# Interleaving weight folding and the first group's preparation at the start of a cross-attention and expert-layer kernel

### What does this kernel compute?

```python
kv_c = kv @ W_kvc
q_c = q @ W_dq
q_nope = (q_c @ W_uq)          # 16 heads x 128
q_rope = _rope(q_c @ W_qr)     # 16 heads x 64
k_nope = kv_c @ W_uk
v = kv_c @ W_uv
k_rope = _rope(kv_c @ W_kr)
scores = (q_nope . k_nope + q_rope . k_rope) * scale
scores = where(in the window, scores, NEG)
attn = softmax(scores)
out = (attn @ v).reshape(b, lq, H * HD) @ W_o
...
x = x + attention(layernorm(x), ctx_2048, ...)
x = x + experts(layernorm(x), ...)
```

### What was edited?

The first group's preparation and the folding become one program, `PRO_NAMES`, over six banks instead of three. The constants, the first rows, the first context (into the x2 tiles, read from there by `context_first`) and the small weights are loaded first, then the weights of the scores' folding, and last W_uv and W_o. The raw weights for the folding lie where `Bo_hi` and `Bo_lo`, the folded output weights, will be written, so W_o no longer waits for a buffer. The folding is cut in two: `fold_up` (the `wa` products) is interleaved with the preparation, `fold_out` (the `wb` products) mostly comes after it. The turned weights are copied out of their banks by VectorE and ScalarE in turns (three tiles of 128 columns a head), and the values' weights by ScalarE, four heads at a time. GpSimd issues the stores of spare rows and the filling of the lists later. The loop over the groups and the expert layer are unchanged.

```diff
-PRO_NAMES = """x0 x1 qc c0 qr00 c1 qr01 qt00 kv qt01 qr10 kvc qr11 qt10 krt qt11 qa0 qa1 qa2 qa3 qa4 qa5
-    qa6 qa7""".split()
+PRO_NAMES = """c0 c1 x0 x1 kv qc kvc qr00 qr01 wa0 krt wa1 qt00 qr10 wa2 qt01 qr11 wa3 qt10 wa4 wa5 qt11 qa0
+    wa6 wa7 qa1 wa8 wa9 qa2 wa10 wa11 qa3 wa12 wa13 qa4 wa14 wa15 qa5 wb0 wb1 qa6 wb2 wb3 qa7 wb4 wb5 wb6 wb7
+    wb8 wb9 wb10 wb11 wb12 wb13 wb14 wb15""".split()
+PRO_SPLITS = """wkvc c0 c1 wdq x0 x1 kv qc kvc wqr0 wqr1 wa0 krt wa1 qt00 wa2 qt01 wa3 qt10 wa4 wa5 qt11 qa0
+    wa6 wa7 qa1 wa8 wa9 qa2 wa10 wa11 qa3 wa12 wa13 qa4 wa14 wa15 qa5 wb0 wb1 qa6 wb2 wb3 qa7 wb4 wb5 wb6 wb7
+    wb8 wb9 wb10 wb11 wb12 wb13 wb14 wb15""".split()
 LAST_NAMES = [n for n in BODY_NAMES if n[:2] in OWN_KINDS]
 
 TURN_AT = {n[:2] + n[3]: i % 3 for i, n in enumerate(n for n in BODY_NAMES if n[:3] in ("pt0", "pv0"))}
 
 
-TURN_NAMES = [f"wt{h}" for h in range(H)]
-SETUP_NAMES = [f"{a}{h}" for h in range(H) for a in ("wa", "wb")]
...
-U_SETUP = Units(SETUP_NAMES)
-U_PRO = Units(PRO_NAMES, U_SETUP)
+U_PRO = Units(PRO_NAMES, banks=(2, 3, 4, 5, 6, 7))
 U_BODY = Units(BODY_NAMES, U_PRO, G - 1)
 U_LAST = Units(LAST_NAMES, U_BODY)
-H_SMALL = 12
-WSPLITS = ["wdq", "wkvc", "wqr0", "wqr1"]
-H_SETUP = Splits(split_names(SETUP_NAMES[:2 * H_SMALL]) + WSPLITS + split_names(SETUP_NAMES[2 * H_SMALL:]))
-H_PRO = Splits(split_names(PRO_NAMES), H_SETUP)
+H_PRO = Splits(PRO_SPLITS)
...
+        uk_r, uq0_r, uq1_r, uv_r = (sb(f"{n}_r", [P, H * HD], F32) for n in ("uk", "uq0", "uq1", "uv"))
+        wo_r = sb("wo_r", [P, H, D], F32)
+        folds.close()
...
+        cT_hi, cT_lo = q_abs[2][:, 0], q_abs[2][:, 1]
...
+        x2 = [sb(f"x2{s}", [P, D], F32) for s in range(GB)]
+        raw = ExitStack()
+        sb = maker(raw)
+        wdq_r = sb("wdq_r", [P, DC, 2 * P], F32)
+        wkvc_r = sb("wkvc_r", [P, DC, KVC], F32)
+        wqr0_r = sb("wqr0_r", [P, H * R], F32)
+        wqr1_r = sb("wqr1_r", [P, H * R], F32)
+        qs_i = sb("qs_i", [P, B], I32)
+        tri_r = sb("tri_r", [P, P], F32)
+        wT = [sb(f"wT{i}", [P, 3, P], F32) for i in range(2)]
+        wvT = [sb(f"wvT{i}", [P, HQ, P], F32) for i in range(2)]
+        zrow = sb("zrow", [P, D], F32)
+        raw.close()
...
             sp.dma_start(cst[:, :], consts).then_inc(w_cst, 16)
+            sp.dma_start(xin[:, :, :], x[0:GB].rearrange("b p d -> p b d")).then_inc(x_in, 16)
+            for s in range(GB):
+                sp.dma_start(x2[s][:, :], ctx[s]).then_inc(ctx0_in, 16)
+            sp.dma_start(wkvc_r[:, :, :], W_kvc.rearrange("(c p) n -> p c n", p=P)).then_inc(w_kvc, 16)
+            load_down()
+            load_small()
             load_up(0)
-            load_out(0)
-            load_up(1)
-            load_out(1)
-            load_up(2)
-            load_out(2)
-            load_up(3)
-            load_small()
-            load_out(3)
-            sp.dma_start(xin[:, :, :], x[0:GB].rearrange("b p d -> p b d")).then_inc(x_in, 16)
+            load_rope()
+            for i in range(1, NQ):
+                load_up(i)
+            for i in range(NQ):
+                load_out(i)
...
-            for k in (5, 6, 7):
-                sp.wait_ge(drained[k], U_SETUP.end[k])
-
+
+            wait_filled(sp, U_PRO, "c1", 0)
             sp.wait_ge(spare_st, 16)
             for s in range(2):
                 sp.wait_ge(y_added[s], 16)
             load_residual(0, 0)
             load_residual(0, 1)
             load_rows(1)
-            load_context(U_PRO, 0, 0)
...
-            def fold_turn(h):
+            def up_turn(h):
 
                 if h % HQ == 0:
-                    pe.wait_ge(w_fold[h // HQ], 16 * N_FOLD)
+                    pe.wait_ge(w_up[h // HQ], 16 * N_UP)
                 o = wait_free(pe, U_TURN, f"wt{h}", 0)
                 cols = slice(h * HD, (h + 1) * HD)
-                for j, w in enumerate((uk_r, uq0_r, uq1_r, uv_r)):
+                for j, w in enumerate((uk_r, uq0_r, uq1_r)):
                     ins = pe.transpose(o[:, j * P:(j + 1) * P], w[:, cols], ident)
                 fill(U_TURN, f"wt{h}", ins)
 
-            def fold(h):
+            def fold_up(h):
 
                 wait_drained(pe, U_TURN, f"wt{h}", 0)
                 t = wT[h % 2]
-                o = wait_free(pe, U_SETUP, f"wa{h}", 0)
+                o = wait_free(pe, U_PRO, f"wa{h}", 0)
                 pe.matmul(o[:, 0:P], t[:, 1, :], t[:, 0, :], start=True, stop=True)
-                fill(U_SETUP, f"wa{h}", pe.matmul(o[:, P:2 * P], t[:, 2, :], t[:, 0, :], start=True, stop=True))
+                fill(U_PRO, f"wa{h}", pe.matmul(o[:, P:2 * P], t[:, 2, :], t[:, 0, :], start=True, stop=True))
+
+            def values_turn(i):
+
+                pe.wait_ge(w_uv[i], 16)
+                o = wait_free(pe, U_TURN, f"wu{i}", 0)
+                for j in range(HQ):
+                    h = i * HQ + j
+                    ins = pe.transpose(o[:, j * P:(j + 1) * P], uv_r[:, h * HD:(h + 1) * HD], ident)
+                fill(U_TURN, f"wu{i}", ins)
+
+            def fold_out(h):
+
                 if h % HQ == 0:
+                    wait_drained(pe, U_TURN, f"wu{h // HQ}", 0)
                     pe.wait_ge(w_o[h // HQ], 16)
-                o = wait_free(pe, U_SETUP, f"wb{h}", 0)
-                fill(U_SETUP, f"wb{h}", pe.matmul(o[:, :], t[:, 3, :], wo_r[h // HQ % 3][:, h % 4, :],
-                                                  start=True, stop=True))
+                o = wait_free(pe, U_PRO, f"wb{h}", 0)
+                fill(U_PRO, f"wb{h}", pe.matmul(o[:, :], wvT[h // HQ % 2][:, h % HQ, :], wo_r[:, h, :],
+                                                start=True, stop=True))
...
+            def context_first(name):
+
+                pe.wait_ge(ctx0_in, 16 * GB)
+                o = wait_free(pe, U_PRO, name, 0)
+                i = int(name[1])
+                for c in range(2):
+                    for s in range(GB):
+                        ins = pe.transpose(o[:, (c * GB + s) * P:(c * GB + s + 1) * P],
+                                           x2[s][:, (2 * i + c) * P:(2 * i + c + 1) * P], ident)
+                fill(U_PRO, name, ins)
...
             u = U_PRO
+            pe.wait_ge(w_cst, 16)
+            context_first("c0")
+            context_first("c1")
             rows(u, 0, 0, "x0")
             rows(u, 0, 0, "x1")
+            latents(u, 0, cT_hi, cT_lo)
             queries(u, 0)
-            context(u, 0, 0, "c0")
+            pe.wait_ge(w_small, 16 * N_SMALL)
+            keys(u, 0)
+            up_turn(0)
+
+            pe.wait_ge(rope_split, 2)
             rotary(u, 0, 0, 0)
-            context(u, 0, 0, "c1")
+            up_turn(1)
             rotary(u, 0, 0, 1)
+            fold_up(0)
+            keys_turn(u, 0, 0)
+            up_turn(2)
+            fold_up(1)
             rotary_turn(u, 0, 0, 0, 0)
-            latents(u, 0)
+            rotary(u, 0, 1, 0)
+            up_turn(3)
+            fold_up(2)
             rotary_turn(u, 0, 0, 0, 1)
-            rotary(u, 0, 1, 0)
-            keys(u, 0)
             rotary(u, 0, 1, 1)
+            up_turn(4)
+            fold_up(3)
             rotary_turn(u, 0, 0, 1, 0)
-            keys_turn(u, 0, 0)
+            up_turn(5)
+            fold_up(4)
+            up_turn(6)
+            fold_up(5)
             rotary_turn(u, 0, 0, 1, 1)
-            for i in range(H // 2):
+            absorbed(u, 0, 0)
+            for i in range(1, 6):
+                for h in (2 * i + 4, 2 * i + 5):
+                    if h + 1 < H:
+                        up_turn(h + 1)
+                    fold_up(h)
                 absorbed(u, 0, i)
+            values_turn(0)
+            fold_out(0)
+            fold_out(1)
+            absorbed(u, 0, 6)
+            fold_out(2)
+            values_turn(1)
+            fold_out(3)
+            absorbed(u, 0, 7)
+            for h in range(HQ, H):
+                if h % HQ == 2 and h + 2 < H:
+                    values_turn(h // HQ + 1)
+                fold_out(h)
+            pe.wait_ge(consts_ready, 3)
             pe.wait_ge(kz_ready, 2)
...
+            def up_turned(h):
+                o = wait_filled(act, U_TURN, f"wt{h}", 0)
+
+                if h >= 2:
+                    wait_filled(act, U_PRO, f"wa{h - 2}", 0)
+                act.activation(flat(wT[h % 2][:, :, :]), o[:, 0:3 * P], ACT.Copy)\
+                    .then_inc(drained[bank_of(U_TURN, f"wt{h}")], 1)
+
+            def folded_up(h):
+                o = wait_filled(act, U_PRO, f"wa{h}", 0)
+                act.activation(A0_hi[:, h, :], o[:, 0:P], ACT.Copy)
+                act.activation(A1_st[:, h, :], o[:, P:2 * P], ACT.Copy).then_inc(hi_done, 1)
+
+            def values_turned(i):
+                o = wait_filled(act, U_TURN, f"wu{i}", 0)
+
+                if i >= 2:
+                    wait_filled(act, U_PRO, f"wb{HQ * (i - 2) + HQ - 1}", 0)
+                act.activation(flat(wvT[i % 2][:, :, :]), o[:, :], ACT.Copy)\
```

(221 more changed lines are left out.)

28 lines of the change are left out of this document (20 added, 8 removed).

### What did one profiled run look like?

The page is one execution under the profiler, slowest core; times in us unless marked ns, Lnnn a source line. Parts: engine busy times, 40 slices in busy tenths (PEclk is TensorE's granted clock), DMA queues, the critical chain, the costliest instruction groups (busy, mean ns, idle before and its releaser), DMA issues. The chain is left out here.

```text
span 1731.5 us, 33460 instructions
## 1 busy us (share of the span) xinstructions
PE 1608.9 (93%) x9912; PEld 1404.0 (81%) x9913; DVE 1181.5 (68%) x2496; ACT 754.0 (44%) x2033; POOL 490.0 (28%) x655
## 2 busy tenths in 40 slices
PE   6799999999999999999999999999984999999993
PEld 4698988989898898989889898988973777778873
DVE  6556777767677776767777676777765765556652
ACT  4243535435353543535354453535442544444441
POOL 1101121212112121211212121121202655566653
PEclk9879999999999999999999999999996999999997
DMA  9101010011101001110100110010305655556554
GB/s 276 37 25 37 25 36 30 30 42 42 36 24 36 30 30 42 42 36 24 36 30 30 42 42 35 26 36 18 103 25 173 174 98 99 95 100 112 101 99 71
DMA packets 59719, 105.34 MB, mean 61 GB/s; under 512 B 8880, under 2 KB 18352, under 8 KB 59696
## 3 DMA queue, kind: packets, MB, share of 16 engines
q0 software_dynamic: 18928, 39.66, 12.8%
q1 hardware_dynamic: 40768, 65.40, 11.2%
HBM read 68.53 MB, written 36.50 MB: 61 GB/s over the span
## 5 line engine op out<-in xcount | busy, mean ns | idle before, releaser
L1015 ACT ACTIVATE probs<-probs,negmax 128x128 f32<-128x128 f32 x512 | 198.7, 391 | 91.8 <-DVE negmax L1251 91.8
L999 ACT ACTIVATE tT_hi<-bank 128x512 fp32r<-128x512 f32 x256 | 150.7, 595 | 190.6 <-PE bank L764 148.0
L1757 POOL TENSOR_TENSOR rotc<-rotc,rots 128x256 f32<-128x256 f32 x64 | 47.4, 740 | 603.8 <-DVE rots L1290 603.8
L999 ACT ACTIVATE q_abs<-bank 128x512 fp32r<-128x512 f32 x192 | 114.7, 598 | 208.5 <-PE bank L695 121.6
L1208 DVE TENSOR_TENSOR tT_lo<-bank,tT_hi 128x512 fp32r<-128x512 f32 x256 | 174.6, 687 | 44.7 <-ACT tT_hi L999 44.0
L606 PE MATMUL bank<-Bo_hi,tT_hi 128*128 128x512 f32 x512 | 204.4, 399 | 0.2 <-DVE tT_lo L1208 0.2
L608 PE MATMUL bank<-Bo_hi,tT_lo 128*128 128x512 f32 x512 | 202.0, 395 | 0.0
L607 PE MATMUL bank<-Bo_lo,tT_hi 128*128 128x512 f32 x512 | 201.8, 394 | 0.0
L1208 DVE TENSOR_TENSOR q_abs<-bank,q_abs 128x512 fp32r<-128x512 f32 x192 | 129.6, 688 | 71.3 <-ACT q_abs L999 68.0
L1850 POOL DMA_INDIRECT rows_out<-ysb,ids x72 | 131.0, 1819 | 84.8 <-issue 55.7
L1690 DVE TENSOR_SCALAR ysb<-bank,listed 128x512 f32<-128x512 f32 x72 | 54.0, 751 | 140.5 <-DMA rows_out<-ysb,ids 139.5
(11 more groups left out here) (246 smaller groups left out, 4547.8 us busy)
## 6 DMA issues: line engine op xcount, KB each, us to landing
xin<-x SPq DMA_DIRECT2D x16, 512.0 KB, 4.1
x<-x SPq DMA_DIRECT2D x32, 256.0 KB, 2.7
xn<-ctx SPq DMA_DIRECT2D x16, 512.0 KB, 3.4
rows_out<-x SPq DMA_DIRECT2D x32, 256.0 KB, 2.0
xn_rows<-xn SPq DMA_DIRECT2D x32, 256.0 KB, 2.0
wi<-L_ffn_wi SPq DMA_DIRECT2D x16, 512.0 KB
wo_r<-L_xattn_W_o SPq DMA_DIRECT2D x4, 1024.0 KB, 10.1
wos<-L_ffn_wo SPq DMA_DIRECT2D x8, 512.0 KB, 5.9
```

What stands on the lines that cost most here:

```text
L999: act.activation(dst, o[:, n0:n1], ACT.Copy).then_inc(hi_done, 1)
L1015: ins = act.activation(probs[:, h, :], probs[:, h, :], ACT.Exp, bias=negmax[:, h:h + 1], accum_out=rowsum[:, h:h + 1])
L1757: pool.tensor_tensor(c_[:, :, 0:h], c_[:, :, 0:h], s_[:, :, h:R], ALU.subtract).then_inc(rot_done, 1)
```

### What were the times without the change?

| what | value |
|---|---|
| time, median of 3 | 1733.12 us (1721.61 to 1734.57) |
| the profiled execution's own time | 1733.29 us |
| its span in the trace | 1731.5 us |
| PE (TensorE) busy | 1608.9 us, 93% |
| DVE (VectorE) busy | 1181.5 us, 68% |
| ACT (ScalarE) busy | 754.0 us, 44% |
| POOL (GpSimd) busy | 490.0 us, 28% |
| mean granted TensorE clock | 0.969 |

### What was predicted before the run?

Only the stretch before the loop was to count, bounded by PE: start at 6 us, 60 us of work, about 7 us of holes, loop near 73. With 18 us there and 3 us of clock, 1733 - 21 = 1712 us, range 1699 to 1725.

### Faster or slower?

The edit saved 1.0% of the run time.

The changed kernel takes 1711.01 us (median of 13 runs, 1707.31 to 1722.73); the kernel before, run beside it, 1732.20 us (13 runs, 1720.24 to 1736.95). The ratio is 0.9896, with a 95% interval of 0.9869 to 0.9923; it is that of the means (1713.58 and 1731.54 us, 18.0 apart), while the medians are 21.2 apart. The profiled execution took 1707.94 us, with a span of 1706.2 us.

The account below looks back on a forecast made before the run.

Parts of the forecast that it names:

- nothing behind the loop's start changes but the clock: Behind the first score matmul at 91.3 us the program is the same; time moves with that start, plus the clock.
- interleaving is what starts the loop sooner: Before the loop, interleaving fills each chain's holes with the other's work; the loop begins 18 us sooner.
- VectorE is the tight engine of the folding: While weights are folded VectorE is busy 9.57 of 10 us; it sheds some 7 of about 57 us before the loop.
- the loop would begin near 73 us: Start of the loop over the groups, from PE work, holes and first start: near 73 us, 18 us sooner than 91.3.
- a start at 6 us: At the kernel's beginning, small loads in front let PE's work start near 6 us, where it began at about 9.5.
- 60 us of PE work: PE's busy time before the loop, estimated at full clock: 60 us.
- 7 us of holes: Before the loop, PE's idle time left in the early chain and at bank hand-overs: about 7 us.
- 68 us of PE work before the loop: PE's busy time before 91.3 us in the old kernel, summed over ten-microsecond windows, partly at a reduced clock: about 68 us.
- the clock would give back 3 us: In the loop's first part, at clock 0.50 from 100 to 110 us, a few us may be spared; counted as 3 us.
- denser work ahead of the loop: Denser work before the loop may spare a few us of the low clock in its first part, or merely move it.
- The way to the other side: Before the loop, interleaving only exchanges waits, W_o's foldings come last, the clock falls lower: about 1736 us; slower by over 1%: 0.03.

### Why the prediction came out right, and where two of its terms did not

The prediction was 1712 us, in a range of 1699 to 1725, and the kernel took 1711.01, against 1732.20 before (ratio of the means 0.9896, 95% interval 0.9869 to 0.9923). The main cause of the outcome is the earlier start of the loop over the groups, 78.2 us in place of 91.3. It comes from interleaving the foldings of the weights with the first group's preparation, together with the copies that ScalarE took over from VectorE. On top of it the lower clock in the loop's first group is met less often. That the total was within 1 us of the measured median was luck: of the 21 us predicted, the earlier start was put 5 us too high (18, measured 13.1), and the clock 5 us too low (3, while 8.1 of the median's 21.2 us are left when the start is taken off). The means differ by 18.0 us only.

**That nothing behind the loop's start changes but the clock.** Right as far as the traces tell. From the first group's end to the last group's end the traces show 1128.2 us before and 1127.8 after.

**That interleaving is what starts the loop sooner.** Right, and shown by undoing it alone: with the same loads, banks and copies but the preparation and the foldings in turn, the loop started at 89.4 us and the kernel took 1728.78 us. The earlier loads, the six banks and buffers for W_o that are free from the start keep only 1.9 of the 13.1 us without the interleaving.

**That VectorE is the tight engine of the folding, so that its relief counts.** Misread for the kernel before, right for the changed one. The prediction set VectorE's 9.57 busy us from 30 to 40 us against PE's 7.84. But while that kernel folded, PE waited 3.7 us for the load of W_o and only 0.6 us for VectorE's copies, and from 20 to 30 us it was busy without a break. VectorE became the engine that PE waits for only with the rest of the change in place: with the eight copies put back from ScalarE into the changed kernel the loop started 7.0 us later, at 85.2, and PE waited 7.5 us for VectorE's copies where it had waited 0.4. The Trainium skill, in the page "Perfetto Trace Analysis", section "Optimization Strategies", says to work on the engines that block the critical path when the matmul engine is idle behind them; the trace with the copies put back agrees: it is VectorE that PE waited for, though PE was the busiest engine of the stretch. Interleaving and relief lean on each other and their effects do not add: 11.2 us are lost when the first is undone and 7.0 when the second is, of 13.1 in all.

**That the loop would begin near 73 us: mis-sized.** The sum was a start at 6 us, 60 us of PE work and about 7 us of holes. The trace after has a start at 7.2 us, 58.0 us of PE work, and 78.2 - 7.2 - 58.0 = 13.0 us of holes. The step that failed is the 7 us of holes. Two stand at the front of the chain: 4.0 us waiting for the layer norm of the first rows, from 9.1 to 13.1, when the folding's first weights were only just landing (between about 11 and 14 us), and 4.6 us, from 20.9 to 25.5, while ScalarE and VectorE split the rotary weights one after the other before the first rotary product. Part of the second might have been filled: the weights of heads 0 to 3 had landed, and PE turned those of head 0 just before it, but its list has the other heads behind the rotary product. How much of it they would have filled was not tried. Just before the loop, 2.0 us more pass while the last banks are emptied. The gain at the start was 13.1 us, not 18. (The sum also began from 68 us of PE work before the loop, where the trace before has 65.31; the 60 us taken from it were near the 58.0 measured all the same.)

**That the clock would give back 3 us: mis-sized, and its reason is not borne out.** In the two traces the first group of the loop went from 81.5 to 71.9 us with the same 472 matmuls, at a mean granted clock of 0.87 and of 1.00, that is 9.6 us. The prediction looked for this in denser work ahead of the loop. The runs show something narrower. PE stands idle for 2 us right before the loop, in both kernels; behind that hole the clock falls in some runs to its lower level, 1.2 GHz (a granted clock of 0.50), for 17 to 21 us in the three traces that show it, though PE is busy all that time, and in others it doesn't. With this hole alone filled by transposes that nobody needs, the kernel before took 1722.83 us and none of ten runs was over 1726.96, while 9 of 13 runs of the unfilled kernel beside it were at 1728.99 or more; the sparse work further ahead was as before. The changed kernel still has the hole, and 5 of its 13 runs lay at 1717.15 to 1722.73 us, the others at 1707.31 to 1711.03; with the hole filled, four runs took 1708.67 to 1711.05, which agrees but is too few to show it. With this hole filled in both kernels the medians are 13.1 us apart. So the median gained 21.2 us, of which 13.1 are the earlier start; most of the rest is that the upper level is met in 5 of 13 runs and no longer in 11 of 13. The Trainium skill, in the page "TensorE: Matmul & The Clock Gate", section "HAM oscillation — how this bites in real kernels", tells of a kernel whose matmuls lose the clock again and again because PE waits for a load between short bursts. The traces here agree that a wait of PE can cost the clock: one of 2 us in front of a long dense stretch was enough, and with a pause of 8.1 us put in ahead of the last eight matmuls before the loop these took 6.03 us in place of 3.60.

**The way to the other side**, in which interleaving only exchanges waits and W_o's foldings form a tail: the tail is there (from 64.8 us to 76.2 PE does nothing but output foldings and the turning of their weights, without a break), but it is work that had to be done anyway and it ran at full clock. The kernel did not come near the 1736 us of that case.

**What stays open:** why the clock falls behind the last hole more often in one kernel than in another. The upper level was met in 44 of all 57 runs of the kernel before and in 5 of 13 of the changed kernel, and in 8 of 10 with the interleaving undone, though that kernel ends its beginning with the same 16 output foldings and the same 2.0 us hole as the changed one; its traced execution did lose the clock. With 10 and 13 runs the last two shares may still differ by chance. That the upper runs are those that lose the clock in the first group is read from one traced execution of each kernel, from the size of the step and from the mean granted clock of every execution, 0.977 to 0.980 in the lower and 0.971 to 0.975 in the upper runs of the changed kernel; only the traced ones show where it was lost.

### What carries over to other kernels?

A serial chain of small steps on several engines is the place to put independent bulk work, and the bulk work should be arranged so that the engine that empties the banks isn't the tight one. Count separately the holes that come before the first bulk work in the list: only work whose data has landed, and that is put there, can fill them. Where PE waits briefly in front of a long dense stretch, look at the clock behind the wait, and at the spread of the runs, since a step of 10 us between two clusters of runs can be the clock and not the program.

### What did the runs show of the hardware?

- Work that nothing needs made a kernel faster: 17 transposes of 128x128 in a hole of 2 us took the kernel before from 1730.64 to 1722.83 us. In the traces the first group behind it then ran at a granted clock of 1.00 (71.9 us) and not 0.87 (81.5 us).
- The clock can fall after a short hole is over and stay low under full load: in the kernel before it was 1.00 through the hole from 89.3 to 91.3 us, fell between 92 and 93 us, and stayed at 0.50 until 113 us while PE was busy throughout.
- The same program with the same hole falls on one of two levels from run to run, 9.3 us apart in the kernel before and 12.0 in the changed one. A change's trace can show either; the comparison of two single traces (25.3 us here) is not the comparison of medians (21.2 us), nor that the comparison of means (18.0 us).
- VectorE's 4.4 us of copies were worth 7.0 us at the loop's start, as PE waited at eight of its 16 copies, 7.5 us in all.
